# Top-64 attention stage of a two-layer decoder: the lower masks' arithmetic, and the places of two copies in the queues of POOL and ACT

## The chip, the cores and the metric

The kernel runs on one NeuronCore of a Trainium2 chip. The metric is the device time of one execution in microseconds, the median of the runs shown. The engines are PE (TensorE, matmul), DVE (VectorE), ACT (ScalarE), POOL (GpSimd) and SP (SyncE, which issues the DMAs). Each works through a queue of its own in order, and they meet at semaphores.

## What is computed

Two decoder layers over x (2 x 512 tokens of 256 channels) with a context of 2 x 1024 tokens. Each layer is self-attention, cross-attention and a feed-forward block. The change concerns the first layer's cross-attention alone, which keeps for each query the 64 largest of 1024 weights:

```python
scores = jnp.einsum('bhqa,bhka->bhqk', q, k) * SCALE      # (2, 16, 512, 1024)
soft = jax.nn.softmax(scores, axis=-1)
vals, idx = jax.lax.top_k(soft, 64)
hard = zeros_like(soft) with vals at idx
w = hard / (hard.sum(axis=-1, keepdims=True) + 1e-09)
e = jnp.einsum('bhqv,bhva->bhqa', w, v)                   # v: the context, 16 channels per head
```

Batch and head together make 32 "heads" of 512 queries by 1024 keys, each in four tiles of 128 queries (k = 0 to 3).

## The kernel before, in words

The stage is a pipeline over heads, written out by hand. All engines run through **slots** (`b_slot`), one per head, and in the slot of head s they also work on the three heads before it. The slots come in a loop of four per pass; the first four and the last ones stand outside it.

For a head, in the order of its life:

- **Scores.** PE multiplies queries and keys (L571) into the PSUM tile `wide[0]`, one tile of 128 x 1024 at a time, and ACT copies each to `b_x` (`b_copy`, L1028). `b_x` holds two heads; a copy waits until the lower mask and the exponential sum of the head two before it have read that place. SP has loaded the keys and queries from DRAM a few slots earlier.
- **Pivot.** DVE takes the 8 largest of each of 16 blocks of 64 scores (`b_block`, L1454), and a sorting network (`b_pivots`, L1487 to L1527) makes of them a pivot, per row a value with between 57 and 64 scores above it, and the shift for the exponentials.
- **Upper masks.** POOL writes for each tile k a mask of the scores above the pivot (`b_above_of`, L1258). It computes (score + negated pivot) x 2^100 and writes the result as one byte. Two buffers serve the four tiles, so mask k waits for PE's use of mask k - 2.
- **The 64th score.** PE computes the scores again into `wide[1]` and adds half the mask (`b_below`, L571 and L590), so that the scores above the pivot are buried. ACT counts the scores above the pivot by an accumulated sign (`b_sign`, L1035). DVE takes the 8 largest of the rest (L1469), compares the count with a table (L1467) and picks of the 8 (and the pivot) the 64th score with an add and a running maximum (`b_least`, L1472), which goes to column 10 of `b_ext`.
- **Lower masks.** POOL writes for each tile a mask of the scores below the 64th (`b_unsel_of`, L1267): (score - 64th score) x -2^100, again one byte. `b_logged` (L1279) copies the head's `b_ext` into a log.
- **Weights.** In the next slot PE computes the scores transposed, adds the shift and the lower masks (`b_turn`, L611, L612, L614), in eight steps of 128 keys over two PSUM tiles. ACT takes the exponential of each (`b_weights`, L1052), and once per tile an exponential with the full sum (`b_total`, L1044). At the end of that slot PE multiplies the weights with the head's values (`b_attend`, L624) into `bank[0]`. The values were copied by POOL from `vB` to `b_vh` (`b_values`, L1273), one of two buffers, which waits until the attend of the head two before has read it.
- **Output.** In the slot after, ACT copies `bank[0]` to `b_oT`, the **output row** (`b_out_row`, L1058), PE turns it back (`b_back`, L634, eight small matmuls with their weight loads) and DVE divides (`b_output`, L1534 to L1537).

In slot s the three older heads are called one, two and three: `one` is at its masks and 64th score, `two` at its weights, `three` at its output. The orders in a slot that matter here:

- PE: for k = 0 to 3: `b_back(three)` if k is 2; `b_below(one, k)`; `b_turn(two, 2k)` and `(two, 2k+1)`; scores k - 1 of the next head. Then the shift of `one`, scores 3, and the eight attends of `two`.
- ACT: for k = 0 to 3: sign k; weights 2k; sum k - 1; weights 2k + 1; copy k - 1; after k = 1 the output row. Then sum 3, the shift row, copy 3.
- POOL, per head: values; upper masks 0 and 1; lower 0, upper 2, lower 1, upper 3, lower 2, lower 3; the log.
- DVE: blocks of the next tiles with the 64th scores of `one` between them, the output of `three`, the last 64th score, then the pivots.

After the last head DVE tests the log (L1597 to L1615): it counts in each row how many of columns 0 to 8 equal column 10, and it tests some conditions on the pivot. If any row fails, all engines enter a second, slow way of the whole stage (`with dve.If`, L1617); otherwise they skip it.

Of the kernel before, what the change touches and what calls it, by code (L numbers as in the profile page):

```python
# [13 lines left out]
P = 128  # L14
# [4 lines left out]
TB = S // P  # L19
# [13 lines left out]
HEADS = B * H  # L33
# [24 lines left out]
ALU = mybir.AluOpType  # L58
# [6 lines left out]
MARK = -3.0e38  # L65
MASKED = -1.0e30
STEEP = 2.0 ** 100
# [3 lines left out]
def decoder(nc, t):  # L71

    with ExitStack() as ctx:
# [5 lines left out]
        def sem(name):  # L79

            if name not in sems:
                sems[name] = ctx.enter_context(nc.semaphore(name))
            return sems[name]
# [5 lines left out]
        def half(i, j):  # L89
            return wide[i][:, 512 * j:512 * j + 512]  # L90
# [96 lines left out]
        b_unsel = b.take(8, SC, dt=BF16)  # L187
# [133 lines left out]
        def wait(eng, name, value):  # L321

            if not (isinstance(value, int) and value <= 0):
                eng.wait_ge(sem(name), value)
# [9 lines left out]
        def ahead(i, j):  # L334

            return (i, j + 1) if j < 3 else (i + 1, 0)
# [595 lines left out]
        def _(act):  # L932
# [37 lines left out]
            for g in range(C * B):  # L970
# [5 lines left out]
                                     scale=-0.5).then_inc(sem("a_qT"), 1)  # L976
# [70 lines left out]
            def b_weights(i, j, kt):  # L1047

                act.wait_ge(sem("b_turned"), i * 32 + (8 * j + kt + 1))
                if kt == 0:  # L1050
                    wait(act, "b_oT_ps", i * 4 + j)
                nc.scalar.activation(b_probs(kt), half(2, kt % 2), ACT.Exp).then_inc(sem("b_probs"), 1)  # L1052

            def b_out_row(i, j):

                act.wait_ge(sem("b_oT_ps"), i * 4 + (j + 1))
                wait(act, "b_o_ps", i * 4 + j)
                nc.scalar.activation(b_oT[0:V1, :], bank[0][0:V1, :], ACT.Copy).then_inc(sem("b_oT"), 1)  # L1058
# [7 lines left out]
            def b_slot(i, j, picked=True, turned=True, more=True):  # L1066

                one, two, three, nxt = back(i, j, 1), back(i, j, 2), back(i, j, 3), ahead(i, j)
                one, two = one if picked else None, two if turned else None
                for k in range(TB):  # L1070
                    if one:
                        b_sign(*one, k)
                    if two:
                        b_weights(*two, 2 * k)
                    if one and k >= 1:
                        b_total(*one, k - 1)
                    if two:
                        b_weights(*two, 2 * k + 1)
                    if more and k >= 1:
                        b_copy(*nxt, k - 1)  # L1080
                    if three and k == 1:
                        b_out_row(*three)
                if one:
                    b_total(*one, 3)
                    b_shift_row(*one)
                if more:
                    b_copy(*nxt, 3)
# [115 lines left out]
            for cc in range(C):  # L1203
                nc.scalar.activation(e_kn[:, cc * B:(cc + 1) * B], half(2, cc)[:, 0:B], ACT.Sqrt,
                                     scale=float(S)).then_inc(sem("e_kn"), 1)
# [35 lines left out]
        @block.gpsimd  # L1241
        def _(pool):

            pool.wait_ge(sem("w_mean"), 1)
            for n in range(3):
                nc.gpsimd.tensor_scalar(w_raw[n], w_raw[n], w_scale[:, n:n + 1], 1.0, ALU.mult, ALU.mult).then_inc(sem("pool_step"), 1)
                pool.wait_ge(sem("pool_step"), 2 * n + 1)
                nc.gpsimd.tensor_scalar(w_raw[n], w_raw[n], ROUND, 1.0, ALU.add, ALU.mult).then_inc(sem("pool_step"), 1)
                pool.wait_ge(sem("pool_step"), 2 * n + 2)
                nc.gpsimd.tensor_scalar(w_raw[n], w_raw[n], -ROUND, 1.0, ALU.add, ALU.mult).then_inc(sem("w_whole"), 1)  # L1250

            def b_above_of(head, k):

                j = head % 4
                if k == 0:
                    pool.wait_ge(sem("b_pivot"), head + 1)
                wait(pool, "b_below", 4 * head + k - 1)
                nc.gpsimd.tensor_scalar(above_top[:, k % 2, :], b_x[:, j % 2 * 4 + k, :], b_npiv[:, j % 2, k:k + 1],  # L1258
                                        STEEP, ALU.add, ALU.mult).then_inc(sem("b_above"), 1)

            def b_unsel_of(head, k):

                j = head % 4
                if k == 0:
                    wait(pool, "b_turned", 8 * (head - 1))
                pool.wait_ge(sem("b_least"), 4 * head + k + 1)
                nc.gpsimd.tensor_scalar(unsel_top[:, j % 2 * 4 + k, :], b_x[:, j % 2 * 4 + k, :], b_ext[:, j % 2, k, 10:11],  # L1267
                                        -STEEP, ALU.subtract, ALU.mult).then_inc(sem("b_unsel"), 1)

            def b_values(head):  # L1270

                wait(pool, "b_oT_ps", head - 1)
                nc.gpsimd.tensor_copy(b_vh[:, head % 2, :], vB[:, head * (CTB * V1):(head + 1) * (CTB * V1)]  # L1273
                                      ).then_inc(sem("b_vh"), 1)

            def b_logged(head):

                pool.wait_ge(sem("b_least"), 4 * head + 4)
                nc.gpsimd.tensor_copy(b_log[:, head * LOG:(head + 1) * LOG],  # L1279
                                      b_ext[:, head % 2].rearrange("p k n -> p (k n)")).then_inc(sem("b_unsel"), 1)  # L1280

            for n in range(4):
                pool.wait_ge(sem(f"stored{n}"), 16 * len(B_UNITS) // 4)
            nc.gpsimd.memset(b_above, 0.0).then_inc(sem("pool_step"), 1)
            nc.gpsimd.memset(b_unsel, 0.0).then_inc(sem("pool_step"), 1)
            pool.wait_ge(sem("pool_step"), 8)
            for head in range(HEADS):
                b_values(head)
                b_above_of(head, 0)
                b_above_of(head, 1)  # L1290
                for k in range(TB):
                    b_unsel_of(head, k)
                    if k < 2:
                        b_above_of(head, k + 2)
                b_logged(head)

            for tt in range(T):
                pool.wait_ge(sem("c_hr"), tt + 1)
                if tt >= 2:
                    pool.wait_ge(sem("c_h_tr"), tt - 1)  # L1300
                nc.gpsimd.tensor_scalar(c_hb[:, tt % 2, :], c_hr[:, tt % 2, :], -ROUND, 1.0, ALU.add,
                                        ALU.mult).then_inc(sem("c_hq"), 1)
# [3 lines left out]
        def _(dve):  # L1306
            steps = [0]

            def link(ins):

                steps[0] += 1
                ins.then_inc(sem("dve_step"), 1)
                dve.wait_ge(sem("dve_step"), steps[0])
# [116 lines left out]
            for g in range(len(B_UNITS)):  # L1430
                if g >= 2:
# [4 lines left out]
                                               scalar=DH ** -0.5 if B_UNITS[g][0] else 1.0, in1=b_part[:, g % 4, 0, :],  # L1436
                                               op0=ALU.mult, op1=ALU.subtract).then_inc(sem("b_rest"), 1)
# [24 lines left out]
            def b_least(i, j, k):  # L1462

                h, n = j % 2, 4 * j + k
                dve.wait_ge(sem("b_below"), i * 16 + (n + 1))
                dve.wait_ge(sem("b_signs"), i * 16 + (n + 1))
                skip = stepped(nc.vector.tensor_scalar(b_skip[:, k % 2, :], below[:], b_ext[:, h, k, 9:10], MARK,  # L1467
                                                       ALU.is_gt, ALU.mult))
                next8 = stepped(nc.vector.max(b_ext[:, h, k, 1:9], wide[1][:]))  # L1469
                after(skip)  # L1470
                after(next8)
                nc.vector.tensor_tensor_reduce(out=b_pick[:, k % 2, :], in0=b_skip[:, k % 2, :], in1=b_ext[:, h, k, 0:9],  # L1472
                                               scale=1.0, scalar=MARK, op0=ALU.add, op1=ALU.max,
                                               accum_out=b_ext[:, h, k, 10:11]).then_inc(sem("b_least"), 1)

            def b_pivots(i, j, fill):
# [113 lines left out]
            for j in range(1, 3):  # L1590
# [3 lines left out]

            log = b_log.rearrange("p (n a) -> p n a", a=11)
            same = b_same.rearrange("p (n a) -> p n a", a=9)
            link(nc.vector.tensor_tensor(same, log[:, :, 0:9], log[:, :, 10:11].broadcast_to([P, HEADS * TB, 9]), ALU.is_equal))  # L1597
            link(nc.vector.tensor_reduce(b_seen, same, AX.X, ALU.add))
            link(nc.vector.tensor_reduce(b_worst[:, 0:1], b_seen, AX.X, ALU.max))
            link(nc.vector.tensor_tensor(same[:, :, 0:2], log[:, :, 1:3], log[:, :, 0:1].broadcast_to([P, HEADS * TB, 2]), ALU.subtract))  # L1600
# [2 lines left out]
                                                op0=ALU.is_gt, op1=ALU.max))  # L1603
# [251 lines left out]
            for bb in range(B):  # L1855
                dve.wait_ge(sem("e_sum_ps"), bb + 1)
                for cc in range(C):
                    n = cc * B + bb
                    ins = nc.vector.scalar_tensor_tensor(out=e_kv[:, bb, cc, :], in0=(half(1, bb), bank[bb])[cc][:, 0:P],
                                                         scalar=e_kr[:, n:n + 1], in1=blockmask[:],  # L1860
                                                         op0=ALU.mult, op1=ALU.mult)
# [145 lines left out]
```

## Time and profile before

| | us |
|---|---|
| median of 3 runs | 1743.4 |
| lowest, highest | 1741.25, 1747.95 |
| profiled execution, its own time | 1746.0 |
| its span in the trace | 1744.2 |
| busy PE, DVE, ACT, POOL | 1336.2, 1129.9, 845.9, 672.6 |
| mean granted TensorE clock | 0.813 of full speed |

An engine's busy time is an average over stages that have different limits, so it doesn't say what sets the end. The stage of the change runs from about 168 to 1310 us, and in it POOL is busy between five and seven tenths of each slice; after it POOL hardly works. What a change in the stage is worth is read from what each engine waited for, in one slot.

### The profile page before, as it was taken

The numbers are of one execution on the slowest core, as the hardware profiler recorded it, in microseconds if no ns is written. First come the engines' busy times: TensorE is split into PE (matmuls) and PEld (weight loads), VectorE is DVE, ScalarE is ACT, GpSimd is POOL, SyncE is SP. The second block draws the span as 40 slices with busy tenths as digits, with TensorE's granted clock in tenths as the row PEclk, the third lists the DMA queues.
The fourth block names the chain that finished last, engine by engine and source line by source line (L and its number), as shares of the span: only waits on it lengthen the run. The fifth ranks groups of instructions, "written<-read, shape, count | busy, mean of one in ns | idle before, by whom it ended". The sixth has DMA issues, their size and how long they took to land.

```text
span 1744.2 us, 22328 instructions
## 1 busy us (share of the span) xinstructions
PE 1336.2 (77%) x5296; PEld 574.6 (33%) x5296; DVE 1129.9 (65%) x5369; ACT 845.9 (48%) x1540; POOL 672.6 (39%) x343
## 2 busy tenths in 40 slices
PE   6794378777777877787778777787863679999987
PEld 2451022222222222222222223222221345555664
DVE  4536877776786677767676676677527755553645
ACT  5324356454655555555455545545421247776241
POOL 0300766565655555655565556555610100000000
PEclk9796578877887788778777787888776889999978
DMA  7014000000000000000000000000000031110001
GB/s 277 0 52 144 1 10 13 15 10 10 14 14 10 9 18 10 9 9 18 10 9 9 17 12 9 10 19 1 1 11 9 1 98 45 44 44 18 1 1 49
DMA packets 34513, 46.25 MB, mean 27 GB/s; under 512 B 5187, under 2 KB 27253, under 8 KB 33653
## 3 DMA queue, kind: packets, MB, share of 16 engines
q1 hardware_dynamic: 34420, 45.32, 7.9%
q14 instruction: 71, 0.57, 0.1%
q8 instruction: 22, 0.36, 0.1%
HBM read 36.39 MB, written 8.91 MB: 26 GB/s over the span
## 4 chain that ended last, share of the span: by engine, by line
PE 46%; DVE 32%; ACT 9%; issue 8%; POOL 2%; DMA 1%; SPq 1%; ACTq 0%; DVEq 0%; POOLq 0%; another core or an unknown queue 0%
PE wide L571 5%; DVE work L1454 5%; DVE work L1512 5%; PE wide L495 4%; PE wide L614 4%; DVE work L1511 4%; PE wide L612 4%; PE bank L801 4%; PE wide L590 4%; PE wide L611 3%; PE bank L634 3%; PE wide L488 3%; DVE work L1469 3%; ACT work L1028 3%; PE wide L791 2%
## 5 line engine op out<-in xcount | busy, mean ns | idle before, releaser
L1267 POOL TENSOR_SCALAR work<-work 128x1024 uint8<-128x1024 f32 x128 | 474.4, 3706 | 202.5 <-DVE work L1472 186.0
L1454 DVE MAX8 work<-work 128x8 f32<-128x64 f32 x2048 | 315.8, 218 | 8.3 <-ACT work L1028 8.3
L571 PE MATMUL wide<-work,w_conv2T 128*128 128x512 bf16 x512 | 204.4, 503 | 92.7 <-ACT work L1028 62.7
L1035 ACT ACTIVATE sq<-work 128x1024 bf16<-128x1024 f32 x128 | 146.1, 1141 | 236.6 <-DVE work L1527 236.6
L1467 DVE TENSOR_SCALAR work<-below,work 128x9 f32<-128x9 f32 x128 | 36.0, 281 | 259.7 <-PE wide L590 140.1
L590 PE MATMUL wide<-w_qkvT,halved 128*128 128x512 bf16 x256 | 114.6, 543 | 115.7 <-POOL w_qkvT L1258 115.7
L1258 POOL TENSOR_SCALAR w_qkvT<-work 128x1024 uint8<-128x1024 f32 x128 | 143.4, 1121 | 73.6 <-DVE work L1527 64.7
L1469 DVE MAX8 work<-wide 128x8 f32<-128x1024 f32 x128 | 156.6, 1223 | 0.0
L1028 ACT ACTIVATE work<-wide 128x1024 f32<-128x1024 f32 x128 | 131.1, 1024 | 50.8 <-POOL work L1267 28.5
L1044 ACT ACTIVATE w_qkvT<-work 128x1024 bf16<-128x1024 f32 x128 | 146.8, 1147 | 0.0
L1052 ACT ACTIVATE xin<-wide 128x512 f32<-128x512 f32 x128 | 76.0, 594 | 136.9 <-PE wide L614 136.9
L1052 ACT ACTIVATE yT<-wide 128x512 f32<-128x512 f32 x128 | 76.0, 594 | 128.3 <-PE wide L614 128.3
L624 PE MATMUL bank<-yT,work 128*17 128x512 f32 x256 | 130.2, 656 | 0.0
L611 PE MATMUL wide<-w_conv2T,work 128*128 128x512 bf16 x256 | 128.5, 502 | 0.0
L614 PE MATMUL wide<-halved,work 128*128 128x128 bf16 x1024 | 123.5, 256 | 0.0
L612 PE MATMUL wide<-sq,ones_bf 3*128 3x512 bf16 x256 | 121.2, 474 | 0.0
L624 PE MATMUL bank<-xin,work 128*17 128x512 f32 x256 | 115.1, 592 | 0.0
L634 PE MATMUL bank<-ident,w_projT 17*128 17x17 f32 x256 | 56.3, 356 | 68.4 <-ACT w_projT L1058 68.4
L1512 DVE TENSOR_TENSOR work<-work 128x256 f16<-128x256 f16 x384 | 107.8, 281 | 0.0
L1511 DVE TENSOR_TENSOR work<-work 128x256 f16<-128x256 f16 x384 | 104.1, 271 | 1.5
L614 PEld LDWEIGHTS wide<-halved,work 128*128 128x128 bf16 x1024 | 69.8, 110 | 79.9 <-issue 79.9
L571 PEld LDWEIGHTS wide<-work,w_conv2T 128*128 128x128 bf16 x512 | 43.1, 113 | 154.3 <-ACT work L1028 72.5
(293 smaller groups left out, 2026.7 us busy)
## 6 DMA issues: line engine op xcount, KB each, us to landing
work<-bk_dram SPq DMA_DIRECT2D x64, 96.0 KB
bk_dram<-work SPq DMA_DIRECT2D x8, 384.0 KB, 5.7
w_conv2T<-bq_dram SPq DMA_DIRECT2D x64, 48.0 KB
work<-dq_dram SPq DMA_DIRECT2D x64, 48.0 KB
work<-dk_dram SPq DMA_DIRECT2D x64, 48.0 KB
vB<-in_ctxV SPq DMA_DIRECT2D x1, 2176.0 KB, 8.8
ctxT<-in_ctxT SPq DMA_DIRECT2D x1, 2048.0 KB, 17.8
work<-bk_dram SPq DMA_DIRECT2D x32, 64.0 KB
```

What stands on the lines that cost most here:

```text
L571: return nc.tensor.matmul(dst[:, 512 * hh:512 * hh + 512], b_q[:, j, k * P:(k + 1) * P], b_k[:, j, 512 * hh:512 * hh + 512], start=True, s ...
L590: last = nc.tensor.matmul(wide[1][:, 512 * hh:512 * hh + 512], halved[:], b_above[:, k % 2, 512 * hh:512 * hh + 512], start=False, stop=True)
L611: nc.tensor.matmul(ps, b_k[:, j, kt * P:(kt + 1) * P], b_q[:, j, :], start=True, stop=False)
L612: nc.tensor.matmul(ps, ones_bf[0:3, :], b_shiftT[0:3, j % 2, :], start=False, stop=False)
L614: last = nc.tensor.matmul(ps[:, k * P:(k + 1) * P], b_unsel[:, j % 2 * 4 + k, kt * P:(kt + 1) * P], halved[:], start=False, stop=(k == TB ...
L624: last = nc.tensor.matmul(bank[0][0:V1, :], b_vh[:, j % 2, kt * V1:(kt + 1) * V1], b_probs(kt), start=(kt == 0), stop=(kt == CTB - 1))
L1028: nc.scalar.activation(b_x[:, j % 2 * 4 + k, :], wide[0][:], ACT.Copy).then_inc(sem("b_s_copied"), 1)
L1267: nc.gpsimd.tensor_scalar(unsel_top[:, j % 2 * 4 + k, :], b_x[:, j % 2 * 4 + k, :], b_ext[:, j % 2, k, 10:11], -STEEP, ALU.subtract, ALU.m ...
L1454: return nc.vector.max(b_cand[:, j % 2, :, blk * TB + k], runs[:, :, blk, :])
L1469: next8 = stepped(nc.vector.max(b_ext[:, h, k, 1:9], wide[1][:]))
L1511: nc.vector.tensor_tensor(dst[:, :, 0], src[:, :, 0], src[:, :, 1], ALU.max)
L1512: steps(nc.vector.tensor_tensor(dst[:, :, 1], src[:, :, 0], src[:, :, 1], ALU.min))
```

## The change

The 64th score is now stored negated: DVE's pick multiplies its sum by -1 and keeps the minimum instead of the maximum. The lower mask adds that column instead of subtracting it. The test at the end adds column 10 to columns 0 to 8 and then compares with zero, which is one DVE instruction more, once. On POOL the copy of the values comes behind the first two upper masks. On ACT the output row comes within k = 0, behind the first of its two exponentials.

```diff
--- before.py
+++ after.py
@@ -1072,14 +1072,14 @@
                         b_sign(*one, k)
                     if two:
                         b_weights(*two, 2 * k)
+                    if three and k == 0:
+                        b_out_row(*three)
                     if one and k >= 1:
                         b_total(*one, k - 1)
                     if two:
                         b_weights(*two, 2 * k + 1)
                     if more and k >= 1:
                         b_copy(*nxt, k - 1)
-                    if three and k == 1:
-                        b_out_row(*three)
                 if one:
                     b_total(*one, 3)
                     b_shift_row(*one)
@@ -1265,7 +1265,7 @@
                     wait(pool, "b_turned", 8 * (head - 1))
                 pool.wait_ge(sem("b_least"), 4 * head + k + 1)
                 nc.gpsimd.tensor_scalar(unsel_top[:, j % 2 * 4 + k, :], b_x[:, j % 2 * 4 + k, :], b_ext[:, j % 2, k, 10:11],
-                                        -STEEP, ALU.subtract, ALU.mult).then_inc(sem("b_unsel"), 1)
+                                        -STEEP, ALU.add, ALU.mult).then_inc(sem("b_unsel"), 1)
 
             def b_values(head):
 
@@ -1285,9 +1285,9 @@
             nc.gpsimd.memset(b_unsel, 0.0).then_inc(sem("pool_step"), 1)
             pool.wait_ge(sem("pool_step"), 8)
             for head in range(HEADS):
-                b_values(head)
                 b_above_of(head, 0)
                 b_above_of(head, 1)
+                b_values(head)
                 for k in range(TB):
                     b_unsel_of(head, k)
                     if k < 2:
@@ -1470,7 +1470,7 @@
                 after(skip)
                 after(next8)
                 nc.vector.tensor_tensor_reduce(out=b_pick[:, k % 2, :], in0=b_skip[:, k % 2, :], in1=b_ext[:, h, k, 0:9],
-                                               scale=1.0, scalar=MARK, op0=ALU.add, op1=ALU.max,
+                                               scale=-1.0, scalar=-MARK, op0=ALU.add, op1=ALU.min,
                                                accum_out=b_ext[:, h, k, 10:11]).then_inc(sem("b_least"), 1)
 
             def b_pivots(i, j, fill):
@@ -1594,7 +1594,8 @@
 
             log = b_log.rearrange("p (n a) -> p n a", a=11)
             same = b_same.rearrange("p (n a) -> p n a", a=9)
-            link(nc.vector.tensor_tensor(same, log[:, :, 0:9], log[:, :, 10:11].broadcast_to([P, HEADS * TB, 9]), ALU.is_equal))
+            link(nc.vector.tensor_tensor(same, log[:, :, 0:9], log[:, :, 10:11].broadcast_to([P, HEADS * TB, 9]), ALU.add))
+            link(nc.vector.tensor_scalar(same, same, 0.0, None, ALU.is_equal))
             link(nc.vector.tensor_reduce(b_seen, same, AX.X, ALU.add))
             link(nc.vector.tensor_reduce(b_worst[:, 0:1], b_seen, AX.X, ALU.max))
             link(nc.vector.tensor_tensor(same[:, :, 0:2], log[:, :, 1:3], log[:, :, 0:1].broadcast_to([P, HEADS * TB, 2]), ALU.subtract))
```

## Rows read from the trace of the kernel before

**Rows 1.** The page's chain that ended last, shares of the span by engine.

```profile
PE 46%; DVE 32%; ACT 9%; issue 8%; POOL 2%; DMA 1%; SPq 1%; ACTq 0%; DVEq 0%; POOLq 0%; another core or an unknown queue 0%
```

**Rows 2.** One line's instructions, L1487: DVE's first pivot step, once per slot.

```profile
L1487 DVE TENSOR_REDUCE work<-work x32: 253/256/274, 168.3 to 1233.7; 128x4 f32<-128x64 f32 x32
```

**Rows 3.** Waits: who waited for whom, us in total, times, longest.

```profile
PE wide L590 <- POOL w_qkvT L1258: 115.7, 34, 15.6
...
PE bank L634 <- ACT w_projT L1058: 68.4, 32, 2.4
...
ACT work L1028 <- POOL work L1267: 28.5, 31, 2.8
```

**Rows 4.** Timeline of PE in the slot from 857.4: start, us, what, idle before.

```profile
876.85 0.59 PE L571 MATMUL wide<-work,w_conv2T 128*128 128x512 bf16 x2
879.82 1.89 PE L634 MATMUL bank<-ident,w_projT 17*128 17x17 f32 x8 [2.37 <-ACT w_projT L1058]
...
882.47 1.06 PE L590 MATMUL wide<-w_qkvT,halved 128*128 128x512 bf16 x2
...
884.42 0.61 PE L614 MATMUL wide<-halved,work 128*128 128x128 bf16 x4
```

**Rows 5.** Timeline of ACT in the same slot.

```profile
872.16 0.60 ACT L1052 ACTIVATE yT<-wide 128x512 f32<-128x512 f32 x1 [1.65 <-PE wide L614]
873.59 0.60 ACT L1052 ACTIVATE yT<-wide 128x512 f32<-128x512 f32 x1 [0.83 <-PE wide L614]
...
878.29 1.02 ACT L1028 ACTIVATE work<-wide 128x1024 f32<-128x1024 f32 x1
879.20 0.57 ACT L1058 ACTIVATE w_projT<-bank 17x512 f32<-17x512 f32 x1
879.67 1.13 ACT L1035 ACTIVATE sq<-work 128x1024 bf16<-128x1024 f32 x1
...
885.07 0.60 ACT L1052 ACTIVATE xin<-wide 128x512 f32<-128x512 f32 x1 [4.17 <-PE wide L614]
```

**Rows 6.** Timeline of DVE in the same slot: the third and fourth 64th score.

```profile
883.57 0.23 DVE L1467 TENSOR_SCALAR work<-below,work 128x9 f32<-128x9 f32 x1 [4.42 <-PE wide L590]
...
889.42 0.23 DVE L1467 TENSOR_SCALAR work<-below,work 128x9 f32<-128x9 f32 x1 [3.37 <-ACT sq L1035]
```

**Rows 7.** Groups by line: busy us, mean ns, idle before and its releasers.

```profile
L1267 POOL TENSOR_SCALAR work<-work 128x1024 uint8<-128x1024 f32 x128 | 474.4, 3706 | 202.5 <-DVE work L1472 186.0 <-PE wide L614 13.1
...
L1258 POOL TENSOR_SCALAR w_qkvT<-work 128x1024 uint8<-128x1024 f32 x128 | 143.4, 1121 | 73.6 <-DVE work L1527 64.7
```

**Rows 8.** Timeline of POOL: upper mask 2, lower mask 3, the values.

```profile
877.10 1.12 POOL L1258 TENSOR_SCALAR w_qkvT<-work 128x1024 uint8<-128x1024 f32 x1
...
891.20 3.71 POOL L1267 TENSOR_SCALAR work<-work 128x1024 uint8<-128x1024 f32 x1 [2.15 <-DVE work L1472]
...
901.60 0.32 POOL L1273 COPY work<-vB 128x136 f32<-128x136 f32 x1 [6.32 <-PE bank L624]
```

**Rows 9.** Timeline of PE in the slot from 473.3: the same two steps.

```profile
494.70 1.06 PE L634 MATMUL bank<-ident,w_projT 17*128 17x17 f32 x8 [2.37 <-ACT w_projT L1058]
...
501.51 1.06 PE L590 MATMUL wide<-w_qkvT,halved 128*128 128x512 bf16 x2
```

**Rows 10.** Stretches: length, busy PE, PEld, DVE, ACT, POOL, granted clock, DMA, GB/s.

```profile
870.50:885.00 14.50, 12.11 (x51) 5.43 (x51) 9.48 (x50) 7.04 (x13) 10.78 (x5) 0.66 0.00 1
...
834.00:851.00 17.00, 12.56 (x48) 5.33 (x47) 10.46 (x59) 7.16 (x12) 9.67 (x5) 0.51 0.00 0
```

**Rows 11.** Timeline of DVE in the pivots: a step of two inputs, early and late.

```profile
893.86 0.27 DVE L1511 TENSOR_TENSOR work<-work 128x256 f16<-128x256 f16 x1
...
897.07 0.27 DVE L1511 TENSOR_TENSOR work<-work 128x256 f16<-128x256 f16 x1
```

**Rows 12.** Groups by line: DVE's 8 largest of 1024 scores.

```profile
L1469 DVE MAX8 work<-wide 128x8 f32<-128x1024 f32 x128 | 156.6, 1223 | 0.0
```

**Rows 13.** One line's instructions, L1597: the comparison in the test of the log.

```profile
L1597 DVE TENSOR_TENSOR work<-work x1: 1357/1357/1357, 1296.6 to 1296.6; 128x1152 f32<-128x1152 f32 x1
```

## The prediction

> **What bounds the kernel now.** I read the chain that ended last first: PE and DVE carry 46% and 32% of it, POOL, whose instruction the change makes cheaper, 2% [rows 1]. So POOL's busy time is no estimate of anything here. Next I cut the stage into slots, from one first pivot step (L1487) to the next: 32 of them, the first at 168.3 and the last at 1233.7 [rows 2], (1233.7 - 168.3) / 31 = 34.4 us each. Then the table of waits: PE waited once per slot for POOL's upper mask (34 times, 115.7 us), and once per head for ACT's output row (32 times, 68.4 us, 2.1 us each); ACT waited 31 times for a lower mask, 28.5 us in all [rows 3]. The wait for the upper mask is that for mask 0 alone, right behind the pivot; masks 1 to 3 were never late in a steady slot. What each wait means is seen in one slot's timelines, that from 857.4 to 891.2.
>
> In it everything starts at once when the pivots end. PE runs without a gap through tiles 0 and 1 and the first next scores, which end at 876.85 + 0.59 = 877.44. It then stands 2.37 us before the turning back (L634) of the head at its output [rows 4]. ACT is why: the output row stands in ACT's queue behind four exponentials and a copy and is issued at 879.20 [rows 5]. The second half of PE's slot, tiles 2 and 3, is queued behind L634. So the third 64th score on DVE waits 4.42 us for PE, and the fourth 3.37 us for ACT's sign 3 [rows 6], which hangs on the chain weights 4 (issued at 885.07, as soon as PE's turn ends at 884.42 + 0.61 = 885.03), sum, weights, copy, sign. The next pivots start when the fourth is done. The loop that sets the slot is thus pivots, PE to its turn 4, ACT to sign 3, last 64th score; PE's stand is in the middle of it.
>
> **The change part by part.**
>
> *Lower masks by an add.* 128 instructions of 3.71 us; the upper masks have the same shape, types and second operation, differ in the add, and take 1.12 [rows 7]. I take 1.12 (the nearest row); the other end is 3.71, where the subtraction is not the reason. POOL loses 128 x 2.585 = 331 us of work. On the path I cost it at nothing. A lower mask is read in the next slot, and only ACT's copies, which reuse the scores' place, wait for it sooner: the 28.5 us before copy 3, which nobody wants before the pivots are over. The masks also delay those queued behind them. Upper mask 2 ran from 877.10 to 878.22 behind lower mask 0 [rows 8], and PE used it at 882.47; without the stand that is 880.10, still later. If PE came 2 us sooner yet, this cover would be gone, and only then do the cheaper masks earn something: with the old masks upper mask 3 ends a lower and an upper mask (3.71 + 1.12) after mask 2.
>
> *Negated pick.* The same instruction with another scale and reduction, 128 times; nothing. *The test* gains one instruction over 1152 elements, serial and once: between 0.3 (nothing but its start) and the 1.36 of its neighbour [rows 13]; I take 1.0.
>
> *Values behind the upper masks.* The copy waited 6.32 us for the attends and ran 0.32 us at 901.60 [rows 8], in time before the pivots ended. Behind the masks it falls into the 1.6 us in which POOL waits for the first 64th score anyway, and its reader, the attends, comes at the end of the next slot. Queued behind it are the lower masks and upper masks 2 and 3, of which none is late by 0.32. Nothing.
>
> *Output row behind the first exponential.* No instruction is added; its two waits (the attends, PE's last turning back) are met before weights 0 can start. It takes 0.57, some 0.47 of queue time, and ACT stands 0.83 us just there [rows 5], so weights 1 is not late; where PE is at full clock that hole is smaller, and weights 1 slips by 0.2 or so, ahead of a b_back that then has time to lose. PE's L634 finds its input 4 us early and starts at 877.44. The 2.37 us go: sign 2 also moves up by 0.47, so ACT is free at 879.67 + 1.13 + 0.1 (the reading of its sum) - 0.47 = 880.4 and can take turn 4 at 885.07 - 2.37 = 882.70. What is late next is the same turn 4, by PE's own work; ACT's 880.4 caps the whole gain at 885.07 - 880.4 = 4.6 per slot. 30 of the 32 waits lie in slots: 1.6 in the first, 1.8 in the five with a loop jump, 2.4 in nearly all others, 66.5 in sum; two lie in the tail and I count them for nothing. Of the 66.5 I take 66.
>
> *TensorE's clock.* With the stand gone PE does not idle ahead of L634. The stretch from 870.5 to 885 has a mean granted clock of 0.66 [rows 10]. Its second part runs at the lower level (1.2 GHz): L634 takes 1.89, the pair L590 1.06 [rows 4]. In another slot, at the same wait, L634 took 1.06 at 2.4 GHz, but the pair L590 behind it again 1.06 [rows 9]: the clock fell behind the stand there too. How much of the half-clock work after L634 becomes full-clock work is the unknown. It is bounded below by 0 (a loss is a rival) and above by ACT's cap, 4.6 - 2.4 = 2.3 per slot. Nearest is that other slot, where L634 alone was faster, by 1.89 - 1.06 = 0.8; I take 0.8 in 28 slots, 22 us.
>
> Sum, against the profiled execution's own 1746.0 (its span is 1744.2, 1.8 less): 1746.0 - 66 - 22 + 1 = 1659. That execution is 2.6 above the median of 1743.4, so the forecast is **1656 us**, 5% less. The forecast's own ends: 1678 with the clock giving nothing, 1615 with all of it (28 x 2.3 = 64).
>
> **The rivals.**
>
> *The clock takes half back.* PE is granted less in the stretch than before, since its idle and busy times fall differently. An estimate: PE's 12.11 busy us at 0.66 [rows 10] would be 12.11 x 0.66 / 0.60 = 13.3 at 0.60, 1.2 more, and the gain per slot is 1.2 instead of 2.4: 1746.0 - 28 x 1.2 + 1 - 2.6 = 1711. For it: in the slot with the loop jump the clock stayed down through 17 us with PE mostly busy, 0.51 [rows 10]. Against: there PE had one more stand ahead of tile 1, and the change takes a stand away.
>
> *Slower, by the same place.* If PE fell to that 0.51 in every slot, the stretch would need 12.11 x 0.66 / 0.51 = 15.7, 3.6 more, against 2.4 gained: 1746.0 + 28 x 1.2 + 1 - 2.6 = 1778. It decides from 12.11 x 0.66 / (12.11 + 2.37) = 0.55 downward; a clock around 0.55 is also how no change would come about.
>
> *Masks that hold up the pivots.* POOL's fourth lower mask lies over the first 3.7 us of the pivots (891.20 to 894.91) [rows 8]. If it held up DVE's sorting steps there, 2.6 us would go from the pivots too: 30 x 2.6 = 78 us more, 1656 - 78 = 1578. Against: the step L1511 at 893.86, under the mask, took 0.27, and at 897.07, with POOL idle, 0.27 [rows 11]. The Trainium skill, "SBUF — State Buffer", section "Who interferes with whom", has the rule that a DVE instruction with two SBUF inputs and a GpSimd instruction that reads SBUF fully block each other; L1511 has two such inputs, and the trace does not agree. By that rule the cheaper masks would be worth those 78 us, by the row nothing.
>
> *The change doesn't do what it says.* If the negation missed a place, rows would fail the test, and the slow way would run: 256 tiles with 8 rounds of a MAX8 of at least 1.22 [rows 12], 2500 us more, over 4200. Against: column 10 has three readers in the code (the masks, the test, and a product of it with itself, where the sign is nothing), and the diff treats the first two.
>
> **How the numbers follow.** The forecast gets 0.75 (1615 to 1678), since the stand is in the loop and its cause is plain; half taken back 0.12 (1680 to 1735); near 0.55, no change, 0.05; slower by the clock 0.04; pivots freed 0.03; the slow way 0.01. The range 1615 to 1705 holds the forecast's cases and half of the second's, about 0.81. About 0.5% is what a measurement of this kernel can tell from no change, 9 us: faster is 0.75 + 0.12 + 0.03 = 0.90, same 0.05, slower 0.05.
>
> **What would show it right or wrong.** Right: L1267 at 1.12 us and POOL's busy time near 340; PE's wait for L1058 gone from the table of waits; L634 starting when the scores before it end; the third 64th score's wait for PE down from 4.42 to about 2; slots of 31 to 32 us; pivots no shorter. Wrong: a new wait ahead of L634 or turn 4 of some 2 us, the stretch from mask 0 to turn 4 at a clock under 0.6, pivots shorter by a microsecond or more, or a time that moves as POOL's busy time does.

## The result and the profile after

| | before | after |
|---|---|---|
| median of 4 runs each, on the same chip, us | 1743.49 | 1630.1 |
| lowest, highest | 1741.25, 1747.95 | 1625.71, 1638.05 |
| profiled execution, its own time | 1746.0 | 1631.7 |
| its span in the trace | 1744.2 | 1629.9 |
| mean granted TensorE clock | 0.813 | 0.847 |

The ratio is 0.9352 with a 95% interval of 0.931 to 0.9393: 113 us less.

The page of the kernel after, its engines (busy time, share, instructions) and the chain that ended last:

```profile
PE 1268.5 (78%) x5229; PEld 549.4 (34%) x5296; DVE 1133.3 (70%) x5370; ACT 837.2 (51%) x1540; POOL 337.9 (21%) x343
...
PE 43%; DVE 37%; ACT 8%; issue 8%; DMA 2%; POOL 1%; SPq 1%; DVEq 0%; ACTq 0%; POOLq 0%; another core or an unknown queue 0%
```

POOL's busy time halved, PE's fell by 68 us with no matmul taken away (1.3% of its records are missing here, so most of the fall is not theirs), and DVE's share of the chain rose from 32% [rows 1] to 37%. Where the time came from is read from the slots, by the same line as in [rows 2]:

```profile
L1487 DVE TENSOR_REDUCE work<-work x32: 252/257/273, 166.9 to 1125.6; 128x4 f32<-128x64 f32 x32
```

(1125.6 - 166.9) / 31 = 30.9 us per slot, against 34.4: 31 x 3.44 = 107 of the 114 us by which the spans differ lie in the slots, 6 in the tail behind the last pivots and 1 ahead of the first. The mean covers several lengths: of the 31 slots nine take 27.7 to 28.2 us, twelve 29.1 to 31.0, five 33.2 to 33.5, and the five with a loop jump 35.2 to 36.3.

PE's wait for ACT's output row ahead of L634, the second line of [rows 3], is now (us, times, longest):

```profile
PE bank L634 <- ACT w_projT L1058: 0.7, 1, 0.7
```

That one wait is in the tail; the 30 in the slots, 66.5 of the 68.4 us, are gone. The other waits of the stage, and the two groups of masks:

```profile
DVE work L1467 <- ACT sq L1035: 109.9, 62, 3.8
PE wide L590 <- POOL w_qkvT L1258: 108.9, 32, 15.5
DVE work L1467 <- PE wide L590: 36.2, 14, 3.6
...
ACT work L1028 <- PE wide L571: 22.8, 26, 8.1
```

```profile
L1258 POOL TENSOR_SCALAR w_qkvT<-work 128x1024 uint8<-128x1024 f32 x128 | 143.4, 1121 | 337.3 <-DVE work L1527 328.6
...
L1267 POOL TENSOR_SCALAR work<-work 128x1024 uint8<-128x1024 f32 x128 | 143.5, 1121 | 329.7 <-DVE work L1472 328.4
```

The lower masks take 1.12 us instead of the 3.71 of [rows 7], by the add alone. ACT's wait of 28.5 us for them has shrunk to 0.3 us, and DVE now waits three times as long for ACT as for PE.

Next the slot from 598.67 to 626.74, PE's timeline, for [rows 4]:

```profile
611.78 0.60 PE L590 MATMUL wide<-w_qkvT,halved 128*128 128x512 bf16 x2 [2.15 <-POOL w_qkvT L1258]
...
614.46 0.61 PE L571 MATMUL wide<-work,w_conv2T 128*128 128x512 bf16 x2 [0.35 <-DVE work L1472]
...
617.06 0.59 PE L571 MATMUL wide<-work,w_conv2T 128*128 128x512 bf16 x2
617.58 1.06 PE L634 MATMUL bank<-ident,w_projT 17*128 17x17 f32 x8
...
619.02 0.59 PE L590 MATMUL wide<-w_qkvT,halved 128*128 128x512 bf16 x2
```

L634 follows the scores before it without a gap, and it and everything behind it run at the upper level: 1.06 and 0.59 where [rows 4] have 1.89 and 1.06. In the slot from 844.50 to 877.82, of the same kernel, they don't:

```profile
857.61 0.60 PE L590 MATMUL wide<-w_qkvT,halved 128*128 128x512 bf16 x2 [2.19 <-POOL w_qkvT L1258]
...
860.29 1.04 PE L571 MATMUL wide<-work,w_conv2T 128*128 128x512 bf16 x2 [0.35 <-DVE work L1472]
...
865.97 1.89 PE L634 MATMUL bank<-ident,w_projT 17*128 17x17 f32 x8
```

The stands are the same, and L634 again has none, but from tile 1 on (860.29) PE is at 1.2 GHz. The two whole slots, and in each the stretch from mask 0 to about turn 4, show what that is worth (length, busy PE, PEld, DVE, ACT, POOL, granted clock, DMA, GB/s):

```profile
598.67:626.74 28.07, 22.67 (x98) 7.61 (x100) 24.92 (x134) 17.79 (x32) 9.51 (x11) 0.94 0.04 15
611.70:620.50 8.80, 8.22 (x50) 3.85 (x51) 8.43 (x49) 6.86 (x13) 5.62 (x7) 1.00 0.01 2
844.50:877.82 33.32, 28.99 (x94) 9.84 (x96) 24.93 (x134) 17.23 (x29) 9.51 (x11) 0.69 0.04 12
857.60:871.20 13.60, 12.88 (x50) 5.58 (x51) 9.73 (x50) 7.05 (x13) 5.90 (x6) 0.58 0.00 1
```

The same 50 matmuls cost 8.22 us at a granted clock of 1.00 and 12.88 at 0.58, and the slots, 28.07 and 33.32, differ by about as much; DVE is busy for 24.9 us in both. Thirty of the 31 slots have this stretch: its granted clock is 1.00 in eight of them, 0.66 to 0.83 in fifteen and 0.50 to 0.58 in seven. Before, it was 0.64 to 0.68 in 21 slots, 0.82 to 0.91 in three and 0.52 to 0.54 in six. The slots of about 30.5 us (clock of the stretch 0.70) stand 3.8 us ahead of mask 0 and begin behind it at the lower level. The waits of the last two 64th scores on DVE say which engine is late, in the slot from 598.67:

```profile
620.75 0.23 DVE L1467 TENSOR_SCALAR work<-below,work 128x9 f32<-128x9 f32 x1 [0.34 <-ACT sq L1035]
...
624.89 0.23 DVE L1467 TENSOR_SCALAR work<-below,work 128x9 f32<-128x9 f32 x1 [1.65 <-ACT sq L1035]
```

and in that from 844.50:

```profile
869.71 0.23 DVE L1467 TENSOR_SCALAR work<-below,work 128x9 f32<-128x9 f32 x1 [3.46 <-PE wide L590]
...
875.97 0.23 DVE L1467 TENSOR_SCALAR work<-below,work 128x9 f32<-128x9 f32 x1 [3.77 <-ACT sq L1035]
```

At full clock PE is no longer late for the third, for which DVE waited 4.42 in [rows 6]; ACT's signs are now last for both, by 0.34 and 1.65 (3.37 for the fourth in [rows 6]). At the lower level the waits are almost those of before.

### The profile page after: what moved, and what is told of

Its sections match the earlier page's. It is cut to its first block, busy times and chain, and to the rows that moved or that the text cites. A ratio compares the mean times of both kernels' runs of the same rounds, so it can differ in the third digit from the quotient of the medians.

```text
span 1629.9 us, 22263 instructions
## 1 busy us (share of the span) xinstructions
PE 1268.5 (78%) x5229; PEld 549.4 (34%) x5296; DVE 1133.3 (70%) x5370; ACT 837.2 (51%) x1540; POOL 337.9 (21%) x343
## 4 chain that ended last, share of the span: by engine, by line
PE 43%; DVE 37%; ACT 8%; issue 8%; DMA 2%; POOL 1%; SPq 1%; DVEq 0%; ACTq 0%; POOLq 0%; another core or an unknown queue 0%
DVE work L1454 7%; PE wide L571 5%; DVE work L1512 5%; DVE work L1511 5%; PE wide L495 5%; PE bank L801 5%; PE wide L612 4%; PE wide L614 4%; DVE work L1469 4%; PE wide L590 3%; PE wide L488 3%; ACT sq L1035 2%; PE bank L634 2%; PE wide L791 2%; PE wide L611 2%
## 5 line engine op out<-in xcount | busy, mean ns | idle before, releaser
L571 PE MATMUL wide<-work,w_conv2T 128*128 128x512 bf16 x510 | 184.9, 455 | 109.7 <-ACT work L1028 59.1
L1267 POOL TENSOR_SCALAR work<-work 128x1024 uint8<-128x1024 f32 x128 | 143.5, 1121 | 329.7 <-DVE work L1472 328.4
L590 PE MATMUL wide<-w_qkvT,halved 128*128 128x512 bf16 x256 | 99.1, 477 | 108.9 <-POOL w_qkvT L1258 108.9
L1467 DVE TENSOR_SCALAR work<-below,work 128x9 f32<-128x9 f32 x128 | 39.0, 305 | 146.7 <-ACT sq L1035 109.9
L624 PE MATMUL bank<-yT,work 128*17 128x512 f32 x256 | 140.7, 701 | 0.0
L612 PE MATMUL wide<-sq,ones_bf 3*128 3x512 bf16 x256 | 116.1, 453 | 14.0 <-issue 9.1
L614 PE MATMUL wide<-halved,work 128*128 128x128 bf16 x1024 | 118.2, 247 | 0.0
L1511 DVE TENSOR_TENSOR work<-work 128x256 f16<-128x256 f16 x384 | 104.2, 271 | 1.5
L571 PEld LDWEIGHTS wide<-work,w_conv2T 128*128 128x128 bf16 x512 | 39.1, 107 | 171.6 <-ACT work L1028 69.0
L611 PE MATMUL wide<-w_conv2T,work 128*128 128x512 bf16 x195 | 90.0, 462 | 0.0
L1318 DVE COPY gate_out<-w_abs 128x1 f32<-128x1 f32 x192 | 29.2, 152 | 87.3 <-PE wide L782 65.6
```

The source lines that it names most:

```text
L571: return nc.tensor.matmul(dst[:, 512 * hh:512 * hh + 512], b_q[:, j, k * P:(k + 1) * P], b_k[:, j, 512 * hh:512 * hh + 512], start=True, s ...
L590: last = nc.tensor.matmul(wide[1][:, 512 * hh:512 * hh + 512], halved[:], b_above[:, k % 2, 512 * hh:512 * hh + 512], start=False, stop=True)
L612: nc.tensor.matmul(ps, ones_bf[0:3, :], b_shiftT[0:3, j % 2, :], start=False, stop=False)
L614: last = nc.tensor.matmul(ps[:, k * P:(k + 1) * P], b_unsel[:, j % 2 * 4 + k, kt * P:(kt + 1) * P], halved[:], start=False, stop=(k == TB ...
L624: last = nc.tensor.matmul(bank[0][0:V1, :], b_vh[:, j % 2, kt * V1:(kt + 1) * V1], b_probs(kt), start=(kt == 0), stop=(kt == CTB - 1))
L1511: nc.vector.tensor_tensor(dst[:, :, 0], src[:, :, 0], src[:, :, 1], ALU.max)
```

## The experiments

A ratio is to the kernel before on the same chip: its median was 1744.78 us beside the row alone, the rest alone, the filled stand and the early signs, and 1744.31 beside the values and the three kernels with fillers on top. The kernel with the last lower mask later was run once, beside one run of 1739.51. The ratios of this section are of means, without the first run of either kernel, and so differ a little from those of the medians.

**The rest alone.** The change without ACT's part: the output row goes back to its old place.

```diff
-                    if three and k == 0:
-                        b_out_row(*three)
...
+                    if three and k == 1:
+                        b_out_row(*three)
```

> The changed kernel with the output row back at its old place: masks by an add, negated pick, values behind the upper masks. Theory: 1743, within 6 us of the kernel before, POOL busy 340 us instead of 673, PE's wait ahead of L634 still 68 us. Rival (masks earn by themselves, by POOL's load or by freeing the pivots): 1700 or less, pivots under 11.5 us.

Measured: 1744.44 us (1736.73 to 1753.74), ratio 1.0006 (0.9983 to 1.0028). Its table of waits and its group of lower masks:

```profile
PE bank L634 <- ACT w_projT L1058: 68.4, 32, 2.4
...
L1267 POOL TENSOR_SCALAR work<-work 128x1024 uint8<-128x1024 f32 x128 | 143.4, 1121 | 432.9 <-DVE work L1472 421.4 <-PE wide L614 11.5
```

The masks are as cheap as in the whole change, POOL has 331 us less to do, and PE's wait of 68.4 us stands to the tenth: nothing is earned. The extra instruction in the test of the log and the negated pick are in this kernel too, and cost nothing that can be measured.

**The row alone.** The kernel before with nothing but the change's move of the output row in ACT's queue.

> The kernel before with the output row's new place alone; the lower masks stay at 3.71 us. Theory (the gain is PE's stand ahead of L634 and the clock that comes with its end): nearly all of the 113 us, 1640 to 1655, the rest being slots at full clock in which upper mask 3, behind the slow lower masks 0 and 1, comes about 1 us late. Rival (the cheaper masks earn a good part by themselves): 1690 or more.

Measured: 1646.8 us (1641.35 to 1649.72), ratio 0.9436 (0.94 to 0.9472), 98 us of the change's 113, as expected. But its table of waits has a line that the kernel after doesn't have like this:

```profile
PE wide L590 <- POOL w_qkvT L1258: 129.0, 58, 15.5
```

58 waits for an upper mask in place of the 32 after. PE's timeline in the slot from 552.74 shows the new ones:

```profile
573.72 0.60 PE L590 MATMUL wide<-w_qkvT,halved 128*128 128x512 bf16 x2 [0.36 <-POOL w_qkvT L1258]
...
578.73 0.98 PE L590 MATMUL wide<-w_qkvT,halved 128*128 128x512 bf16 x2 [1.44 <-POOL w_qkvT L1258]
579.50 0.63 PE L611 MATMUL wide<-w_conv2T,work 128*128 128x512 bf16 x1
```

Upper masks 2 and 3 are late, by 0.36 and 1.44 us, behind lower masks of 3.71; and behind the second stand L611 takes 0.63, the lower level. POOL runs its last two lower masks into the next pivots, which begin at 581.55, and there one DVE step is longer. POOL's timeline:

```profile
577.55 1.12 POOL L1258 TENSOR_SCALAR w_qkvT<-work 128x1024 uint8<-128x1024 f32 x1
578.76 7.51 POOL L1267 TENSOR_SCALAR work<-work 128x1024 uint8<-128x1024 f32 x2
```

and DVE's, around the place where the first of the two ends and the second begins (578.76 + 7.51 - 3.71 = 582.56):

```profile
582.03 0.46 DVE L1489 TENSOR_SCALAR work<-work 128x4 f32<-128x4 f32 x1
...
582.68 1.54 DVE L1494 TENSOR_TENSOR work<-work 128x512 f16<-128x512 f32 x1
```

The kernel after has, for L1494:

```profile
L1494 DVE TENSOR_TENSOR work<-work 128x512 f16<-128x512 f32 x32 | 21.7, 679 | 0.0
```

Slots whose PE is at the upper level up to its wait for mask 3 take 28.8 to 29.1 us here, against 28.1 after; the one shown takes 28.8. In the slot behind it, where a mask starts inside the pivots, the pivots take 12.5 us instead of 11.8, and the slot 30.1. The mean slot is (1138.15 - 168.27) / 31 = 31.3, 0.36 more than after, 11 of the 15.5 us by which the two spans differ (1645.4 and 1629.9).

**The values back ahead of the masks,** the rest of the change as it is:

```diff
+                b_values(head)
                 b_above_of(head, 0)
                 b_above_of(head, 1)
-                b_values(head)
```

> The changed kernel with the copy of the values back ahead of the upper masks. e1 and the changed kernel differ by 16.7 us; this says whether the masks or the place of the values make it. Theory (the masks: upper mask 3 late behind slow lower masks, and slow masks that start inside the pivots): 1630, within 6 us of the changed kernel. Rival (the values' place: upper mask 0 behind a copy that waits for the attends): 1640 to 1647, and PE's wait for mask 0 longer.

Measured: 1622.46 us (1619.66 to 1638.68), ratio 0.9321 (0.926 to 0.9381). That is 7.6 us below the change, a little outside the 6 expected, but the interval overlaps that of the change (0.931 to 0.9393) nearly whole. With the cheap masks, the place of the values is worth nothing that these runs can tell; what lies between the row alone (0.9436) and this kernel (0.9321) or the change (0.9352) is put down to the masks: 15 to 20 us by the ratios, with an uncertainty of about 10.

**The stand filled.** What is the clock worth by itself? In the kernel before, PE gets eight useless multiplications into a free bank just ahead of L634, where it stands anyway. The output row stays late.

```diff
+            def b_fill(three, one, n):
+
+                wait(pe, "b_out", three[0] * 4 + three[1])
+                for _ in range(n):
+                    nc.tensor.matmul(bank[1][:, :], halved[:], b_q[:, one[1], :], start=True, stop=True)
...
+                        if one:
+                            b_fill(three, one, 8)
                         b_back(*three)
```

> The kernel before, output row at its old place, with 8 matmuls of 128 x 512 bf16 without use put into PE's stand ahead of L634 (bank 1, overwritten by L634). PE must wait as long for the output row, but does not idle. Theory that half of the gain beyond the 66 us is clock: after the stand L634 takes 1.06 instead of 1.89 and the pairs L590 0.59 instead of 1.06, slots near 32.3 instead of 34.2, 1690 to 1715. Rival (the clock in the second half does not hang on the stand): 1743 or up to 20 more, since 8 matmuls at 1.2 GHz last longer than the stand.

Measured: 1695.95 us (1695.39 to 1696.91), ratio 0.9722 (0.9692 to 0.9752): 49 us less, for 240 matmuls more. PE's timeline around the filled stand (the filler is L633; L634 has become L640):

```profile
848.95 1.89 PE L633 MATMUL bank<-w_conv2T,halved 128*128 128x512 bf16 x8
851.49 1.06 PE L640 MATMUL bank<-ident,w_projT 17*128 17x17 f32 x8 [0.65 <-ACT w_projT L1066]
852.48 0.60 PE L571 MATMUL wide<-work,w_conv2T 128*128 128x512 bf16 x2
852.92 0.59 PE L590 MATMUL wide<-w_qkvT,halved 128*128 128x512 bf16 x2
```

In this slot, which begins at 829.02, PE starts L640 22.5 us behind the first pivot step; in that of [rows 4], which begins at 857.42, L634 starts after 22.4. PE can't start it any sooner, and yet the time falls, because what follows is at the upper level (1.06, 0.60, 0.59) where [rows 4] have 1.89 and 1.06. The wait for the row is still there, so these 49 us are the clock's.

**The last lower mask later.** POOL waits before lower mask 3 of a head until its next pivots are done, so that no mask runs beside the pivots' first steps.

```diff
                     wait(pool, "b_turned", 8 * (head - 1))
+                if k == 3 and head + 1 < HEADS:
+                    pool.wait_ge(sem("b_pivot"), head + 2)
                 pool.wait_ge(sem("b_least"), 4 * head + k + 1)
```

> The changed kernel with lower mask 3 held back until the next head's pivots are done, so that no mask of POOL starts inside them. In the kernel before and in the changed one DVE's L1489 (4 elements) takes 0.61 us, its like L1490 0.16, and it ends about 1.1 us after the start of that mask, whether the mask lasts 3.71 or 1.12. Theory (a mask that starts holds up DVE's next instruction of that kind for about 1.1 us, whatever its own length): L1489 at 0.16, the pivots 0.4 to 0.5 shorter, about 11.4; the total may be longer, as the next copy 3 and the blocks behind it come later. Rival (L1489 is long by itself, as the reader of the step before): 0.61 as before.

Measured, one run: 1711.08 us. The time says nothing on the question, since copy 3 and the next blocks now come late; the pivots do. They take 11.36 us (833.91 to 845.27) in place of 11.8. One step differs, in this kernel's groups (L1489 has become L1491)

```profile
L1491 DVE TENSOR_SCALAR work<-work 128x4 f32<-128x4 f32 x32 | 4.9, 152 | 0.0
```

from that of the kernel after:

```profile
L1489 DVE TENSOR_SCALAR work<-work 128x4 f32<-128x4 f32 x32 | 20.0, 624 | 0.0
```

In the kernel after, a timeline has the mask and the step side by side,

```profile
816.42 1.12 POOL L1267 TENSOR_SCALAR work<-work 128x1024 uint8<-128x1024 f32 x1 [5.12 <-DVE work L1472]
816.93 0.64 DVE L1489 TENSOR_SCALAR work<-work 128x4 f32<-128x4 f32 x1
```

and in the kernel before, where the mask begins at 891.20 and runs to 894.91 [rows 8]:

```profile
891.71 0.63 DVE L1489 TENSOR_SCALAR work<-work 128x4 f32<-128x4 f32 x1
```

The step ends 1.15 us behind the start of a mask of 1.12 us, and 1.14 us behind the start of one of 3.71. The mask does hold up DVE, and for a stretch at its beginning that is as long under either mask; a cheaper mask frees none of this. With the row alone there is a second such stretch: the L1489 at 582.03 (0.46 instead of 0.15) begins 3.27 us behind the start of the mask at 578.76 and ends with it, at 582.49 and 582.47. Whether that is the end of the one mask or already the next, queued right behind it, the runs don't tell. So slow masks cost the pivots nothing more where one begins just ahead of them, as in [rows 8], but something where one ends and the next begins inside them.

**ACT's signs earlier.** In the change, ACT is what the last 64th scores wait for at full clock. Here it counts the signs of tiles 1, 2 and 3 one place sooner; they need only the pivot.

```diff
                     if one:
-                        b_sign(*one, k)
+                        for n in {0: (0, 1), 1: (2,), 2: (3,)}.get(k, ()):
+                            b_sign(*one, n)
```

> The changed kernel with ACT's signs one tile earlier (signs 0 and 1 ahead of weights 0, sign 2 in k = 1, sign 3 in k = 2). In the changed kernel the last two 64th scores still wait for a sign, 1.65 us in a fast slot and 3.7 in a slow one. Theory (the loop now ends with ACT's chain): sign 3 leaves the chain, about 0.8 us per slot, 1605. Rival (PE's tile 3 is as late as the sign): 1630, same as the changed kernel.

Measured: 1588.45 us (1578.48 to 1600.42), ratio 0.913 (0.9076 to 0.9183), 42 us below the change where 25 were expected. Its table of waits has this one line for L1468 (it was L1467), and none for ACT:

```profile
DVE work L1468 <- PE wide L590: 86.0, 64, 3.8
```

Slots at full clock take 26.6 instead of 28.1. That the gain was larger than expected fits the slots at the lower level, where sign 3 was late by 3.77 and not by 1.65; this was not tried by itself.

**Fillers on top.** Nine useless multiplications in the 2.2 us before mask 0, in the change (filler alone), and with the early signs (signs and filler); in a third kernel six more ahead of scores 3 (signs and two fillers).

```diff
+                    if three and one and k == 0:
+                        b_fill(three, one, 9)
...
+                if three and one and more:
+                    for _ in range(6):
+                        nc.tensor.matmul(bank[0][:, :], halved[:], b_q[:, one[1], :], start=True, stop=True)
```

> The changed kernel with 9 matmuls of 128 x 512 bf16 without use on PE at the start of a slot, ahead of tile 0's products, where PE waits 2.2 us (3.9 in slots that begin at 1.2 GHz) for upper mask 0. Nothing on the path is removed. Theory (what is left of the spread between slots of 28.1 and 30 to 36 us is the clock, and it falls behind PE's idle times): the slots at 33 and 30.5 us come down towards 28.1, up to 65 us, 1570 to 1600. Rival (the clock falls for something else): 1630 or up to 20 more, where the 9 matmuls outlast the wait.

> Signs one tile earlier as in e4 and the 9 useless matmuls of e5. Theory: the two gains add up nearly, since one is ACT's chain and the other PE's clock, 1588 less 30 to 60: 1530 to 1560. Rival (with the signs early PE's own work is the loop, and filling delays it): 1588 or more.

> e7 with 6 more useless matmuls (bank 0) ahead of the last next scores, where PE waits 1.9 us for ACT's copy 2. Theory: what e7 leaves at 1.2 GHz, the first attends above all, goes to 2.4 GHz, but the attends lie beside the pivots, so 0 to 20 us less than e7. Rival: the 6 matmuls outlast the wait and push the attends past the pivots, 10 us more than e7.

Measured: the filler alone 1610.99 us (1587.66 to 1628.01), ratio 0.9265 (0.9204 to 0.9326); signs and filler 1551.76 (1549.78 to 1557.5), 0.8889 (0.8862 to 0.8915); signs and two fillers 1538.07 (1536.56 to 1541.19), 0.882 (0.8792 to 0.8848). The filler alone is a miss in size: 19 us below the change, where 30 to 60 were expected. Signs and filler lie within the 1530 to 1560 expected, and the second filler gives 14 us of the 0 to 20. Its profiled run, 1587.66, has 28.0 to 28.2 us in nearly all slots without a jump, but its other runs took 19 to 40 us more, with a lower mean clock; what sets that from run to run stays open. With the early signs the same filler holds in every run. In the last of them (L1487 has become L1499)

```profile
L1499 DVE TENSOR_REDUCE work<-work x32: 255/259/266, 167.6 to 1029.8; 128x4 f32<-128x64 f32 x32
```

gives (1029.8 - 167.6) / 31 = 27.8 us per slot, at a mean clock of 0.913. It is the fastest version of this study, 92 us below the change.

## Why the prediction was right, and where it was off

It said 1656 us, 1615 to 1705; the median is 1630.1. Direction and cause were right, and 26 us were missing.

**The stand: right.** The only part that earns anything alone is the row's place (98 us, against 0 for the rest), L634 starts when the scores before it end, and 66.5 of the 68.4 us of waits are gone.

**The clock: right in its mechanism, mis-sized.** The step "L634 alone was faster, by 1.89 - 1.06 = 0.8; I take 0.8 in 28 slots, 22 us" is the one that failed. The row alone earned 98, so by subtraction the clock gave some 32 beside the 66, even with masks in the way; the filled stand, with no other gain in it, gave 49; the whole change left 113 - 66 = 47 to clock and masks. The row chosen was a slot in which L634 ran at the upper level and the clock fell behind it. The pair in the second line of [rows 9] is not tile 2's, right behind the stand, but tile 3's; tile 2's is

```profile
496.14 0.88 PE L590 MATMUL wide<-w_qkvT,halved 128*128 128x512 bf16 x2
```

so the reading that the clock fell there holds, only the step was another. But that slot, from 473.33, was 31.8 us long where the usual was 34.3. It is 2.5 less with the stand in place, so a slot of the kernel before already suggested three times the 0.8. The runs show slots that stay at the upper level throughout, where tile 2's pair takes 0.59, and others that fall. The cap of 4.6 per slot failed with it: from the usual 34.3 before, the best slots are 34.3 - 28.1 = 6.2 shorter. It kept ACT's places ahead of sign 2 where [rows 5] have them, but there too ACT had waited for a PE at 1.2 GHz. In the slot of rows 4, before the stand, PE's timeline has

```profile
873.34 1.06 PE L571 MATMUL wide<-work,w_conv2T 128*128 128x512 bf16 x2
```

where the slot after has 0.61 at 614.46. The low stretch ahead of the stand should have been in the term from the start.

**The masks: right by themselves, wrong in company.** "On the path I cost it at nothing" holds with the stand in place (1.0006). The text named the condition: if PE came 2 us sooner yet, "this cover would be gone, and only then do the cheaper masks earn something". With the row alone PE came sooner than that, by the clock, and upper masks 2 and 3 were late by 0.36 and 1.44. The condition was right, the judgement that it would not arise was not, and that was the clock's term again. Its price, together with that of slow masks that start inside the pivots, was 15 to 20 us, uncertain by about 10; how the two share it was not separated.

**Values, pick, test: right.** None of them shows in a time; the test's added instruction takes 0.76 us, where 1.0 was taken.

**The rivals.** Of the clock taking half back, or all, nothing is seen in the mean (0.847 after 0.813). In single slots it did happen: that from 844.50, at 0.58 in the stretch, takes 33.3 us, 1.0 less than the usual 34.3, where the rival had 1.2. That masks hold up the pivots was refuted in its size: the pivots take 11.8 us in the usual slot with either mask. But the evidence against it was half of what there was: L1511 runs freely under a mask, L1489, a few steps earlier, doesn't, and loses 0.5 us in both kernels. The slow way was priced with 256 tiles, where the stage has 128 (32 heads of four); it never ran. The Trainium skill, "SBUF — State Buffer", section "Who interferes with whom", counts tensor_scalar among the DVE operations that can take the ports shared with GpSimd when their operands allow it, and says that the later of the two waits until the first has finished. The trace agrees that L1489 is held, and that it is held to the end of a mask of 1.12 us (1.15). It doesn't agree that it is held to the end of one of 3.71 (1.14).

**The signs in the profile.** L1267 at 1.12, POOL near 340 (337.9), the wait for L1058 gone: as said. The third 64th score's wait was to be "about 2". Over the slots its mean is 1.8, but it comes to 0.34, for ACT, in a slot at full clock and to 3.46, for PE, in one at 0.58. Slots were to be 31 to 32; the mean is 30.9, of lengths from 28 to 36. Of the signs of being wrong one did show: the stretch was below 0.6 in seven slots of 30. It was so in six before, so this sign could not tell the two apart.

## What to carry to other kernels

Look for the place where the engine on the path stands, and ask which queue its input is in: a copy of 0.57 us, moved ahead by a few instructions in each slot, was worth 98 us here. Where the engine that stands is PE, price the granted clock of the work behind the stand, and of the low stretches ahead of it, at both levels; fillers that add nothing but work bought part of it back here. The cheaper instruction on an engine off the path earned nothing by itself, and something once the path in front of it had become shorter, so such an edit is to be judged after the one that shortens the path, not only before.

## What was not expected of the hardware

- The same POOL instruction over 128 x 1024 numbers to bytes takes 3.71 us with subtract and multiply and 1.12 with add and multiply, in 128 instructions each.
- A POOL mask that starts just ahead of DVE's L1489 holds it up until some 1.14 us behind the mask's start, whether the mask lasts 1.12 or 3.71; with the row alone it was held, too, in the last half microsecond of one of 3.71 that had another right behind it. L1511, a step of two inputs, runs under the longer one at its usual 0.27 [rows 11]. With the row alone L1494, too, took 1.54 instead of 0.68 where a mask started beside it.
- Two slots of one program, with the same instructions and stands of 2.15 and 2.19 us ahead of mask 0, ran at 0.94 and 0.69 of the clock and took 28.07 and 33.32 us. What tips a slot to one or the other was not settled. With fillers in the stands more of the work ran at the upper level (a mean clock of 0.913 with both, against 0.847), but the filler alone did not do so alike in every run (0.856 to 0.893).
